# Rebuilding the lead of a fused state-space and FFN kernel, moving the issue of its gate weights, and spreading its last normalisation

**Trace summary.** One profiled execution on the slowest core, in us unless ns is written; L12 is line 12 of the kernel. 1 busy time (PEld: TensorE's weight loads), 2 busy tenths in 40 slices (PEclk: granted clock), 3 DMA queues, 4 the chain that ended last, 5 costly groups with the idle time before them and its releaser, 6 DMA issues.

```text
span 2083.0 us, 28664 instructions; the slowest of 8 cores (2068.0 to 2083.0 us)
## 1 busy us (share of the span) xinstructions
PE 1960.9 (94%) x11056; PEld 1059.9 (51%) x11056; DVE 717.3 (34%) x1121; ACT 530.6 (25%) x582; POOL 355.6 (17%) x546
## 2 busy tenths in 40 slices
PE   2589999999999999999999999999999999979996
PEld 2378864455444444445444444445444444558852
DVE  5656424343531232253441222252321122221124
ACT  4386400364331000165342000052231000021101
POOL 2033220131311100012221200012112200013300
PEclk9699999999999999999999999999999999989998
DMA  7577996654465543474445634274456443299854
GB/s 242 171 285 262 348 347 235 248 197 142 172 222 190 209 146 132 162 283 162 167 177 201 253 148 158 111 263 140 161 203 223 173 178 139 88 338 323 306 212 174
DMA packets 87251, 431.83 MB, mean 207 GB/s; under 512 B 10064, under 2 KB 10064, under 8 KB 66512
## 3 DMA queue, kind: packets, MB, share of 16 engines
q0 software_dynamic: 74448, 340.82, 46.0%
q1 hardware_dynamic: 12672, 89.18, 11.5%
HBM read 226.80 MB, written 33.55 MB: 125 GB/s over the span
## 4 chain that ended last, share of the span: by engine, by line
PE 85%; DMA 6%; DVE 3%; issue 2%; ACT 2%; DVEq 0%; SPq 0%; ACTq 0%; POOL 0%; POOLq 0%
PE ps L815 29%; PE ps L775 26%; PE ps L787 26%; DMA arena<-wg 3%; PE ps L679 2%; DMA out<-arena 2%; PE ps L695 2%; DVE arena L960 1%; DMA arena<-by 1%; DMA arena<-x1sp 1%; DMA arena<-wu 1%; PE ps L723 1%; PE ps L725 1%; DVE arena L1072 0%; ACT L641 0%
## 5 line engine op out<-in xcount | busy, mean ns | idle before, releaser
L775 PE MATMUL ps<-arena 128*128 128x512 bf16 (+1 forms) x3520 | 656.2, 340 | 33.1 <-DVE arena L1123 16.0
L787 PE MATMUL ps<-arena 128*128 128x512 bf16 (+1 forms) x3520 | 648.3, 338 | 0.9 <-ACT arena L641 0.5
L815 PE MATMUL ps<-arena 128*128 128x512 bf16 x2816 | 608.6, 379 | 0.0
L775 PEld LDWEIGHTS ps<-arena 128*128 128x128 bf16 x3520 | 347.1, 99 | 309.0 <-issue 45.8
L787 PEld LDWEIGHTS ps<-arena 128*128 128x128 bf16 x3520 | 344.4, 98 | 262.3 <-issue 1.4
L641 ACT ACTIVATE arena<-ps,arena 128x512 bf16<-128x512 f32 (+1 forms) x220 | 132.2, 602 | 1235.7 <-PE ps L775 1234.9
L815 PEld LDWEIGHTS ps<-arena 128*128 128x128 bf16 x2816 | 275.5, 98 | 331.9
L1123 DVE SCALAR_TENSOR_TENSOR arena<-ps,arena 128x512 bf16<-128x512 f32 (+1 forms) x220 | 141.4, 643 | 769.8 <-PE ps L787 740.7
L429 POOL DMA_DIRECT2D arena<-wg x220 | 122.2, 556 | 1249.3 <-PE ps L787 1187.3
L1132 DVE TENSOR_SCALAR arena<-arena 128x5632 bf16<-128x5632 bf16 x76 | 123.8, 1629 | 318.8 <-DMA arena<-wd 318.7
L431 POOL DMA_DIRECT2D arena<-wu x220 | 127.2, 578 | 2.4 <-issue 2.4
(11 more groups left out here) (112 smaller groups left out, 617.1 us busy)
## 6 DMA issues: line engine op xcount, KB each, us to landing
arena<-wg POOLq DMA_DIRECT2D x220, 512.0 KB, 3.9
arena<-wu POOLq DMA_DIRECT2D x220, 512.0 KB, 4.7
arena<-wd POOLq DMA_DIRECT2D x76, 1408.0 KB, 6.4
arena<-uprev SPq DMA_DIRECT2D x16, 1024.0 KB, 7.3
arena<-u SPq DMA_DIRECT2D x16, 1024.0 KB, 10.7
x1sp<-arena SPq DMA_DIRECT2D x16, 1024.0 KB, 4.3
arena<-x1sp SPq DMA_DIRECT2D x16, 1024.0 KB, 8.5
out<-arena SPq DMA_DIRECT2D x16, 1024.0 KB, 6.5
```

Source lines behind the costliest of these rows:

```text
L775: mm = t.matmul(ffn_bank(p, 2 * hb)[:, 0:n_tok], wgb[b][:, kt * 128:(kt + 1) * 128], xnt[p % 2][:, kt * n_tok:(kt + 1) * n_tok], start=(kt ...
L787: mm = t.matmul(ffn_bank(p, 2 * hb + 1)[:, 0:n_tok], wub[b][:, kt * 128:(kt + 1) * 128], xnt[p % 2][:, kt * n_tok:(kt + 1) * n_tok], start ...
L815: mm = t.matmul(s2_bank_ap(p, dg, ti), Hbuf[:, hb * n_tok + ti * 128: hb * n_tok + (ti + 1) * 128], wdp[r][:, o * 512:(o + 1) * 512], star ...
```

**Timings so far.**

| | before |
|---|---|
| time, median of 3 (lowest to highest) | 2094.2 us (2087.42 to 2094.77) |
| profiled execution: own time / span of its slowest core | 2084.53 us / 2083.0 us (core 5) |
| spans of the eight cores | 2068.0 to 2083.0 us |
| granted TensorE clock, by core | 0.979 to 0.983 |
| busy: PE / DVE / ACT / POOL | 1960.9 / 717.3 / 530.6 / 355.6 us |
| share of the chain that ended last: PE / DMA / DVE / issue / ACT | 85 / 6 / 3 / 2 / 2 % |

**Reference program.**

```python
# u: (4, 4096, 2048) f32; 32 complex states; HID = 5632; integer weights 0..255, zero point 128
def attn(u):                              # diagonal state-space layer
    Lam_bar = exp(Lam * Delta)
    B_bar = ((Lam_bar - 1.0) / Lam)[:, None] * (B_re + 1j * B_im)
    Bu = einsum('bld,nd->bln', u, B_bar)
    xs = associative_scan(x[t] = Lam_bar * x[t-1] + Bu[t])
    return 2.0 * real(einsum('bln,dn->bld', xs, C_re + 1j * C_im)) + D * u
def ffn(x):                               # each product scaled by a row scale
    return qlinear(silu(qlinear(x, wq_gate, s_gate)) * qlinear(x, wq_up, s_up), wq_down, s_down)
x = x + layernorm(attn(layernorm(x)))
x = x + layernorm(ffn(layernorm(x)))
```

**Patch.** The lead gets lists of its own on every engine. B comes in already transposed and without its coefficient, and C without its factors; the coefficient goes into the tables of the scan, which GpSimd now computes (`coefficients`). The four input tiles are loaded first; B, C and the weights are issued by GpSimd. In pass 0, D times the input is made by TensorE with diagonal matrices and y stays in eight PSUM banks; half of the transposed tiles are copied out by VectorE. In all passes GpSimd issues a block's gate weights when the gate product is done that frees the buffer, and no longer after the up product too. In the last pass, the four tiles of the last normalisation of the pass before run at hidden blocks 2, 4, 11 and 13 in place of 2, 3, 4 and 5.

```diff
-L4_APPLY = (2, 3, 4, 5)
+L4_APPLY = ((2, 3, 4, 5),) * 4 + ((2, 4, 11, 13),)
...
-    def y_bank(q, qu):
+    def y_bank(q, k, qu):
+        if q == 0:
+            return ps[4 * k + qu]
         return ps[s5_base(q) + 3] if qu % 2 == 0 else ps[7 - s5_base(q)]
+
+    def xt_bank(q, h):
+        return psb[h] if q == 0 else tr_bank(q, h)
...
+    LEADJOBS = 3 * NO[0]
+
+    def wait_evac(eng, n, h):
+        if n >= LEADJOBS:
+            eng.wait_ge(tp_ev, LEADJOBS + 2 * (n - LEADJOBS) + h + 1)
+        elif h == 0:
+            eng.wait_ge(tp_ev, n + 1)
+        else:
+            eng.wait_ge(tpd_ev, n + 1)
...
-        u_tile(0, 0)
-        q_.dma_start(bxs[:, :], d_in["bx"]).then_inc(b_in, 16)
-        q_.dma_start(bys[:, :], d_in["by"]).then_inc(b_in, 16)
-        u_tile(0, 1)
-        u_tile(0, 2)
-        u_tile(0, 3)
-        q_.dma_start(cas[:, :], d_in["ca"]).then_inc(c_in, 16)
-        q_.dma_start(cbs[:, :], d_in["cb"]).then_inc(c_in, 16)
+        q_.dma_start(dcol, d_in["dcol"]).then_inc(dcol_in, 16)
+        for j in range(4):
+            u_tile(0, j)
         q_.dma_start(sgbuf[:, :], d_in["sg"]).then_inc(k_in, 16)
         q_.dma_start(subuf[:, :], d_in["su"]).then_inc(k_in, 16)
-        q_.dma_start(sdrep[:, :], d_in["sd"]).then_inc(k_in, 16)
         for j in range(4, 2 * NO[0]):
             u_tile(0, j)
         for k in range(NO[0]):
             x1_store(0, k)
+        q_.dma_start(sdrep[:, :], d_in["sd"]).then_inc(sd_in, 16)
...
+    def coefficients(g):
+
+        def mul(out, a, b):
+            g.tensor_tensor(out, a, b, ALU.mult).then_inc(coef_p, 1)
+
+        g.wait_ge(coef, 16)
+        g.wait_ge(coef_a, 5)
+        g.wait_ge(sin_ok, 2)
+        mul(c_are, c_r, cosraw[:, 0:1])
+        mul(c_aim, c_r, sinraw[:, 0:1])
+        g.wait_ge(coef_p, 2)
+        g.tensor_scalar(c_c1, c_are, -1.0, None, ALU.add).then_inc(coef_p, 1)
+        mul(c_p, c_aim, c_lim)
+        mul(c_p2, c_aim, c_lamre)
+        g.wait_ge(coef_p, 5)
+        mul(c_c1l, c_c1, c_lamre)
+        mul(c_q2, c_c1, c_lim)
+        g.wait_ge(coef_p, 7)
+        g.tensor_tensor(c_q, c_c1l, c_p, ALU.add).then_inc(coef_p, 1)
+        g.tensor_tensor(c_dimn, c_p2, c_q2, ALU.subtract).then_inc(coef_p, 1)
+        g.wait_ge(coef_p, 9)
+        mul(c_dre, c_q, c_rden)
+        mul(c_dim, c_dimn, c_rden)
...
+        g.wait_ge(coef_p, 17)
+        g.tensor_scalar(tab4[:, :], cosraw[:, :], c_a, None,
+                        ALU.mult).then_inc(coef_p, 1)
+        g.tensor_scalar(sinb[:, :], sinraw[:, :], c_b, None,
+                        ALU.mult).then_inc(coef_p, 1)
+        g.tensor_scalar(rtab[:, :], rtab[:, :], c_r, None,
+                        ALU.mult).then_inc(tabs_ok, 1)
+        g.wait_ge(coef_p, 19)
+        g.tensor_tensor(tab4[:, :], tab4[:, :], sinb[:, :],
+                        ALU.add).then_inc(tabs_ok, 1)
...
+        g.wait_ge(konst, 4)
+        g.wait_ge(dcol_in, 16)
+        for kt in range(16):
+            g.tensor_scalar(ddiag[:, kt * 128:(kt + 1) * 128], id_bf[:, :],
+                            dcol[:, kt:kt + 1], None,
+                            ALU.mult).then_inc(diag_ok, 1)
...
+        g.wait_ge(u_in[0], 16)
+        g.dma_start(bt[:, :], d_in["bt"]).then_inc(b_in, 16)
+        coefficients(g)
         g.wait_ge(u_in[1], 16)
-        g.wait_ge(u_in[3], 16)
-        weights(0, 0)
-        weights(0, 1)
-        for k in range(NO[0]):
-            skip_term(k)
-
-        g.wait_ge(w12_ok, 2)
-        for hb in range(2, RING[0]):
+        g.dma_start(w1[:, :], d_in["ca"]).then_inc(c_in, 16)
+        g.dma_start(w2[:, :], d_in["cb"]).then_inc(c_in, 16)
+        for hb in range(RING[0]):
             weights(0, hb)
+        g.dma_start(drep[:, :], d_in["drep"]).then_inc(d_rep_in, 16)
         for p in range(NP):
             for hb in range(HB):
                 if hb + RING[p] < HB:
+                    g.wait_ge(g_mm, p * HB + hb + 1)
+                    gate_weights(p, hb + RING[p])
                     g.wait_ge(u_mm, p * HB + hb + 1)
-                    weights(p, hb + RING[p])
+                    up_weights(p, hb + RING[p])
...
+        sqrt_a(0)
+        apply_a(0, 0)
+        sqrt_a(1)
+        apply_a(0, 1)
+        evac_a(0, 0)
+        sqrt_a(2)
+        apply_a(0, 2)
+        evac_a(0, 1)
+        sqrt_a(3)
+        apply_a(0, 3)
+        evac_a(0, 2)
+        evac_a(0, 3)
+        root_y(0)
+        root_y(1)
+        root_x(0)
+        apply_x(0)
+        evac_x(0, 0)
+        root_x(1)
+        apply_x(1)
+        evac_x(0, 1)
...
-        t.wait_ge(b4_ok, 1)
-        for kt in range(16):
-            tr = t.transpose(psb[kt // 8][:, (kt % 8) * 128:
-                                          (kt % 8 + 1) * 128],
-                             b4[:, kt * 128:(kt + 1) * 128], id_bf[:, :])
-            if kt % 8 == 7:
-                tr.then_inc(bt_mm, 1)
...
+        def skip_products(k):
+
+            wait_evac(t, tj["a", 2 + k], 0)
+            wait_evac(t, tj["a", 2 + k], 1)
+            if k == 0:
+                t.wait_ge(diag_ok, 16)
+            else:
+                t.wait_ge(carry_ok, 2)
+            for kt in range(16):
+                t.matmul(y_bank(0, k, kt // 4)[:, (kt % 4) * 128:
+                                               (kt % 4 + 1) * 128],
+                         t1T[1][:, kt * BLK + k * 128:
+                                kt * BLK + k * 128 + 128],
+                         ddiag[:, kt * 128:(kt + 1) * 128],
+                         start=(kt % 4 == 0), stop=False)
...
+        transposes(0, 0, t1buf[0], a_app, 1)
+        transposes(0, 1, t1buf[1], a_app, 2)
+        bu_product(0, 0)
+        transposes(0, 2, t1buf[0], a_app, 3)
+        transposes(0, 3, t1buf[1], a_app, 4)
+        skip_products(0)
+        carry(0, 0)
+        bu_product(0, 1)
+        carry(0, 1)
+        for qu in range(4):
+            y_quarter(0, 0, qu)
+        skip_products(1)
+        for qu in range(4):
+            y_quarter(0, 1, qu)
+        t.wait_ge(x1_ok, 1)
+        for k in range(NO[0]):
+            transposes(0, tj["x", k], xnbuf, xn_ok, k + 1, xt_bank)
...
+        def evac_half(n, dst, bank):
+            v.wait_ge(tp_mm, 2 * n + 2)
+            v.tensor_copy(dst, bank.rearrange(
+                "p (k t) -> p k t", k=8)).then_inc(tpd_ev, 1)
...
-        v.tensor_scalar(bys[:, :], bys[:, :], c_sdim, None,
-                        ALU.mult).then_inc(coef, 1)
-        v.wait_ge(coef, 27)
-        v.scalar_tensor_tensor(b4[:, :], bxs[:, :], c_dre, bys[:, :],
-                               ALU.mult, ALU.add).then_inc(b4_ok, 1)
...
-        def transposed_b():
-            for h in range(2):
-                v.wait_ge(bt_mm, h + 1)
-                v.tensor_copy(bt[:, 1024 * h:1024 * (h + 1)],
-                              psb[h][:, :]).then_inc(bt_ev, 1)
-
-        def output_matrix():
-            v.wait_ge(c_in, 32)
-            v.tensor_scalar(w1[:, :], cas[:, :], c_s1, None,
-                            ALU.mult).then_inc(w12_ok, 1)
...
+                for c in range(4):
+                    uc = ub[:, 512 * c:512 * c + 512]
+                    v.scalar_tensor_tensor(
+                        uc, y_bank(0, k, c), rs_y[go % 2], uc, ALU.mult,
+                        ALU.add).then_inc(y_hd if c < 3 else x1_ok, 1)
+                return
...
+        stats_a(0, 0)
+        stats_a(0, 1)
+        norm_a(0, 0)
+        stats_a(0, 2)
+        norm_a(0, 1)
+        evac_half_a(0)
+        stats_a(0, 3)
+        norm_a(0, 2)
+        evac_half_a(1)
+        norm_a(0, 3)
+        evac_half_a(2)
+        scan(0, 0)
+        evac_half_a(3)
+        carry_copy(0, 0)
+        scan(0, 1)
+        carry_copy(0, 1)
+        stats_y(0, 0)
+        stats_y(0, 1)
+        norm_y(0, 0)
+        residual(0, 0)
+        norm_y(0, 1)
+        stats_x(0, 0)
+        residual(0, 1)
+        norm_x(0, 0)
+        stats_x(0, 1)
+        evac_half_x(0)
+        norm_x(0, 1)
+        evac_half_x(1)
...
-                        if hb == L4_APPLY[ti] + 1:
+                        if hb == L4_APPLY[p][ti] + 1:
```

More of the change, by code:

```diff
@@ L67, in build_program @@
     din("drep", [128, D], F32)
-    din("bx", [128, D], F32)
-    din("by", [128, D], F32)
+    din("dcol", [128, 16], F32)
+    din("bt", [128, D], F32)
     din("ca", [128, D], F32)
@@ L136, in build_program @@
     t64 = vf32(130, 64)
+    tmp = vf32(130.5, 32)
+    tmp2 = vf32(130.75, 32)
+    cosraw = vf32(131, 256)
+    sinraw = vf32(132, 256)
+    sinb = vf32(133, 256)
+    ddiag = vbf(134, 2048)
+    dcol = vf32(138, 16)
     def y4(p, ti):
@@ L406, in scnt_at @@
                    if bb == b and go < OT[q] + NO[q])
+    def coefficients(g):
[19 more added lines that the diff above has]
+        mul(c_dim, c_dimn, c_rden)
+        g.wait_ge(signs, 12)
+        g.wait_ge(coef_p, 11)
+        mul(c_ta, c_m1, c_dre)
+        mul(c_tb, c_m2, c_dim)
+        mul(c_tc, c_m1, c_dim)
+        mul(c_td, c_m2, c_dre)
+        g.wait_ge(coef_p, 15)
```

(150 more changed lines are left out.)

122 lines of the change are left out of this document (30 added, 92 removed).

**After the run.** New time over old: 0.975, so faster.

The changed kernel takes 2040.97 us (median of 4, 2039.08 to 2043.29) where the kernel before, run beside it, takes 2093.33 us: a ratio of 0.975 with a 95% interval of 0.973 to 0.977, or 52.4 us less. The changed kernel's profiled execution took 2039.08 us (slowest span 2037.4 us, core 0). Only 45.6 us lie between the slowest spans of the two profiled executions, since the one of the kernel before was shorter than its others (2084.53 us against 2087 to 2095 us).

The account below looks back on a forecast made before the run. TensorE was taken to bound the kernel except in the lead, ten short gate-weight waits and the last pass's start. Gains of 12 + 11 + 18 = 41 us, less 1 us, gave 2054 us, range 2041 to 2072.

Parts of the forecast that it names:

- the mis-sized term: Gate weights issued one up product earlier: most of the 15.7 us of gate-product waits (longest 2.8 us) go, taken as 11 us.
- The lead: Before the first gate product: input tiles first and coefficients off VectorE start the statistics earlier, for 12 us gained.
- The start of the statistics: In the lead: the first input statistics, at 22.44 us before, can start near 12 us.
- The failed step: Lead after statistics: GpSimd's tables, product-scan-carry chain and diagonal products return part of 10 us; C-to-gate way stays near 31 us.
- The D products: In the lead: TensorE's diagonal products were named among the things that return part of the 10 us.
- The last pass: Start of last pass: stalls of 10.43 and 4.63 us go, some 15 us, plus about 3 us of slow products: 18 us.
- The loss of 1 us: Down product's scale vector: its load now stands ahead of the next pass's input, so 1 us was taken off the gain.
- The way to a slower kernel: In the lead: GpSimd's serial list ends some 55 us later, holding back C and first weights, about 2109 us; slower 0.03.

**Why the prediction was wrong in size.**

The direction and the mechanism of each of the three parts were right: an earlier start of the lead, earlier gate weights, and no waits for x1 in the last pass. The sum was too small: 41 us less 1 us were forecast, the change gave 52.4 us, and the time of 2040.97 us lies just outside the range of 2041 to 2072 us.

- The main cause of the outcome, and the mis-sized term: the earlier issue of the gate weights. The prediction said that most of the 15.7 us for which gate products wait for their weights would go, and took 11 us. With that part alone the kernel took 2069.7 us, a ratio of 0.9877 (20.7 to 30.6 us less), the largest share of the three. The waits fell as forecast with that part alone (slowest core 16.1 to 5.9 us, gate and up weights together; with all three parts to 11.6 us). What failed is the price: the term was read as the waits' own length on one core of one execution. Among the cores of one execution a microsecond of waiting goes with 1.5 us of time or more, in part because a product behind a wait can run at a lower granted clock (5.20 us at 0.69 where its neighbours take 3.62 us at 1.00). And the waits are unequal (8.7 to 19.1 us on the eight cores before), while the time is that of the slowest core: that part alone took 17.6 us from the mean core and 23.9 us from the slowest. That all of the excess over the waits is the clock was not shown.
- The two profiled executions, before and after, do not show this miss. There the stretch from the first gate product to the last pass shortens by 11.06 us, just what was forecast, and the excess seems to lie in the lead alone. The traced execution of the kernel before was a short one: its slowest core took 2083.0 us, where seven other executions have 2092.0 us in the mean. In the mean of the eight cores that stretch took 1720.9 to 1727.5 us in three traced kernels with the old gate issue, and 1708.1 and 1711.3 us in two with the new one. No trace shows where the 9 us of the other executions lie.
- The lead: 12 us forecast. The first gate product came 19.5 us earlier on the profiled cores (88.85 to 69.37 us), 18 us in the mean of the eight; the new lead alone gave a ratio of 0.9931 in time (8.6 to 20.5 us). The 12 us do not follow from their own steps: statistics 10.4 us earlier and 0.9 us on the way to the gate product make 11.3 us, and a part was to be returned. The start of the statistics was forecast well (near 12 us; 11.87 us, from 22.44). The failed step is that the stretch behind it would give part of this back: from the first statistics to the first C product it fell from 34.5 to 29.6 us, and from there to the gate product, which was to take 31 us, from 31.9 to 27.9 us. VectorE's eight additions of D times the input to y, 5.3 us of that last stretch before, are gone from it, because TensorE makes this sum now. GpSimd's slow tables were done at 29.0 us, ahead of their first use at 34.5 us, whereas on VectorE they delay the gate product by 6.3 to 7.9 us. The D products, booked as a cost, showed none: without them the mean start of the first gate product was 0.4 us later. C products of 512 columns started 0.43 us apart before, at a granted clock of 0.50, and 0.22 us apart after, at 1.00: the lower and the upper of the two levels, 1.2 and 2.4 GHz. The Trainium skill, "TensorE: Matmul & The Clock Gate", section "Wait — 56ns, not 53.3ns?", gives 426.7 ns at 1.2 GHz and 215.7 ns at 2.4 GHz for such products; the trace agrees.
- The last pass: 18 us forecast, 15.05 us in the traces of the profiled cores and a ratio of 0.9911 alone (14.2 to 22.8 us). The mechanism was as put: VectorE's wait for the stored x1 fell from 21.7 to 0.4 us. With the last normalisation alone, weight waits of 0.7 to 2.9 us a core take the place of the stalls.
- The loss of 1 us, forecast because the scale vector of the down product is now loaded ahead of the next pass's input, was not tried by itself.
- The parts add up: 23.9 us (gate weights), 14.4 us (lead) and 16.1 us (last pass), each alone, make 54.4 us on the slowest core, against 52.7 us together. Beside the 11, 12 and 18 us of the forecast they are 12.9 us more, 2.4 us more and 1.9 us less. The way to a slower kernel, GpSimd's serial list holding back C and the weights, did not occur: C and the first weights were issued by 34.3 us, and up to 140 us no gate product of the slowest core waited for weights.

The new lead alone made the first gate product 17.6 us earlier and gave about 14.4 us in time. In its profiled execution the stretch from the first gate product to the last pass was 3.6 us longer than in the traced execution of the kernel before; whether this is the change or chance stays open.

**What to carry to other kernels.**

Price a short DMA wait of TensorE above its own length, by comparing the cores of one execution (here 1.5 to 1.8 us of time for one of waiting in three kernels with long waits), and forecast for the slowest core: a change that makes the cores more equal is worth more in time than on the mean core. A profiled execution can be milder than the timed ones; where the two differ (2084.5 and 2093 us here), the waits read from it are a low estimate. Work that fills a wait of TensorE in a lead that is a chain of waits can be free, and work put on the one engine whose list carries the lead counts in full (the tables on VectorE: statistics 6.4 us later, first gate product 6.3 to 7.9 us later).

**What was not expected of the hardware.**

In the changed kernel GpSimd took 0.93 us for a product of a 128x256 f32 tile with a column of scalars that VectorE did in 0.35 us in the kernel before, and 0.65 us for one of 128x128 bf16 (16 in 10.43 us). The Trainium skill, "GPSIMD Engine Reference", section "4.1 Engine selection", calls such one-input operations roughly line-rate on GpSimd; here the first of them takes 2.7 times VectorE's time. Waits of nearly the same length had different prices: after 2.76 us the next gate product took 5.20 us, after 2.96 us on another core 3.61 us.
